# Memory attention on one core: which engine weighs the gathered rows, the order of VectorE's tile, tensor tiles without a loop, and what spectral mixing waits for

## The chip, the cores and the metric

One Trainium2 chip, one core of it. The metric is the device time of one execution in microseconds: the median of the runs, with one further execution recorded by the profiler. TensorE does matmuls, VectorE (DVE in the rows), ScalarE (ACT) and GpSimd (POOL) the rest; SyncE issues plain DMAs.

## The reference

A small image tower in float32 with B = 32 images of 64 x 64. Cut to what matters here:

```python
for i in range(4):                                   # Fourier layers, 32 channels
    x1 = fourier_layer(h, fw[i])                     # rfft2, per-mode 32x32 mixing of 12+12 x 12 modes, irfft2
    x1 = jax.nn.relu(conv1x1(x1, w1_w[i], w1_b[i]))
    h = h + conv1x1(x1, w2_w[i], w2_b[i])
...                                                  # tokens, latent attention, routed FFN, similarity attention
def _pk(x, Wq_pk, pk_keys):                          # product keys: 8 heads, 64 x 64 keys, the best 16 of 4096
    q = (x @ Wq_pk).reshape(b, n, P, HEADS, DIM_KEY).transpose(2, 0, 1, 3, 4)
    sim = jnp.einsum('pbnhd,pkhd->pbnhk', q, pk_keys)
    scores, idx = jax.lax.top_k(sim, PK_TOPK)
    ...
    final_scores, pk_idx = jax.lax.top_k(score, FINAL_TOPK)
    final_indices = jnp.take_along_axis(index, pk_idx, axis=-1)
    return (jax.nn.softmax(final_scores, axis=-1), final_indices)
```

Each token then takes, for each head, the weighted sum of its 16 chosen rows of a key table and a value table (here one table with 128 columns), and attends over the tokens of its image with the results. This last part is called memory attention below.

## The kernel before

**The tower** (function `fourier_layers`, the first third of the time) runs four layers, three in a loop and the last written out. A layer begins with spectral mixing (L487): 12 blocks of 12 modes, each mode two small matmuls from `specf` and `mixf`, copied out by ScalarE and VectorE in turn through a ring of four PSUM banks. Ahead of it TensorE waits for `signed` (the mixing weights, loaded and signed by GpSimd long before) and for `ready`: VectorE, in `small_weights`, makes `w1`, `w2`, `dc` and `hw` (head_now, L834) for the layer once the spectrum of the layer before is complete (`dc_in`, counted up at L709). Mixing reads only `specf` and `mixf`; `w1` is first read by the L494 matmuls behind the mixing, `hw` in the chunks behind those.

**Memory attention** (`memory_attention`, about the second half) walks over 16 tiles of 128 tokens (two images). Of the 8 heads, four (GH) gather: GpSimd issues 64 indirect DMAs a tile (L2128), 16 for each head, each fetching one row of 128 floats for each of the 128 tokens, into `got[:, hd]`, of which there is one for each head. The other four (DENSE) are computed on TensorE over the whole table: 32 steps a tile (STEPS), 8 for each head. In step n TensorE does `masked` (L1802), `scores` of step n+1 (L1797), `marks` of step n+2 (L1787), then extras tied to certain n, then `weighted` (L1811). ScalarE does `exp_scores` (L1823), in some steps two `weigh_row` (L1719: one gathered row times its weight, in place), `penal` (L1817) of step n+2, and extras. Each engine carries out its queue in order, so that a wait holds all that stands behind it.

VectorE's part of tile t is `vector_tile`. It chooses the rows of tile t+1 (`rank_first`, `rank_rest`, `pair_best`, `place_rows`, `weigh_rows` with u = t+2, which posts `rows` and `wts`), makes the counts that TensorE needs for the dense heads (`count_steps`, L1710 to L1713), splits float32 values into three bf16 parts (`split_rest`, `split_low`, with ScalarE's `split_mid` between them), does the softmax of the attention of tile t-1, and sums the gathered rows of tile t: for heads 0 and 1, which ScalarE has weighed, by a reduction (`add_row`, L1727), for heads 2 and 3 by a product and a reduction (`sum_row`, L1734 and L1736). GpSimd's gather of head hd of tile t+1 waits for the rows to be posted and for the slot: the reduction of heads 0 and 1 (`summed`), the product of heads 2 and 3 (`slot_free`).

Tile t's gathered heads enter the attention in tile t+1: `turn_kv` at n = 6 and 8 there. TensorE's tiles 1 to 13 are one loop; tiles 0, 14 and 15 are written out. ScalarE and VectorE loop over pairs of tiles, 1 to 12, and write out the others. In a loop, a wait's value is computed in a register, and `wait_for` adds a semaphore increment to it.

## Time and profile before

| | us |
|---|---|
| median of 3 runs | 2921.27 (2914.54 to 2923.36) |
| profiled execution, device time | 2913.7 |
| its span | 2911.9 |

| engine | busy, share of the span |
|---|---|
| TensorE, matmuls | 2561.6, 88% |
| VectorE | 1745.9, 60% |
| ScalarE | 1372.1, 47% |
| GpSimd | 1165.0, 40% |

The shares are means over unlike stages: GpSimd, at 40% overall, hardly works ahead of the memory attention and is busy in nearly every slice of it. "Issue" in the rows is idle time of an engine that no wait in the profile explains; GpSimd's issues of indirect DMAs have some of it between any two. Idle time in brackets behind a row of a timeline lies just before it and names what ended it.

### The profile page before, as it was taken

To read this page: it belongs to the slowest core of one execution; us is meant where nothing else is said; L and a number is where in the kernel's file an instruction comes from. 1 tells how busy PE (TensorE), PEld (TensorE's weight loads), DVE (VectorE), ACT (ScalarE), POOL (GpSimd) and SP (SyncE) were. 2 spreads that over 40 slices of the span, in tenths; PEclk is the share of its full clock that TensorE was granted. 3 is DMA by queue.
4 is the path that set the end of the run, shared out by engine and by line. 5 is a ranking of instruction groups with operands and counts; after the bars stand their busy time and mean duration, and the time that the engine had idled before them with its cause. 6 is when DMAs were issued, how large, how long until landed. Compare 5 with 4: busy or idle time off the path is not lost.

```text
span 2911.9 us, 65904 instructions
## 1 busy us (share of the span) xinstructions
PE 2561.6 (88%) x23485; PEld 1969.7 (68%) x23741; DVE 1745.9 (60%) x5018; ACT 1372.1 (47%) x2757; POOL 1165.0 (40%) x1069
## 2 busy tenths in 40 slices
PE   7999999999999997559249999999999999999987
PEld 5565756575657434323138888888888888888987
DVE  3433343334333534565779877778787878877843
ACT  0422142214221421234237677666676666776764
POOL 2100010001000000000276777777777777777774
PEclk6999799979997996569569999999999999999998
DMA  2100010001000000000511112111111111121111
GB/s 89 66 0 0 2 66 0 0 2 66 0 0 2 1 0 5 2 0 1 169 50 45 50 50 51 51 50 50 50 51 50 51 51 49 49 52 50 51 50 37
DMA packets 45736, 106.20 MB, mean 36 GB/s; under 512 B 23041, under 2 KB 23361, under 8 KB 44673
## 3 DMA queue, kind: packets, MB, share of 16 engines
q0 software_dynamic: 33792, 69.27, 9.2%
q1 hardware_dynamic: 11633, 32.67, 3.3%
q8 instruction: 209, 3.42, 0.5%
q14 instruction: 102, 0.84, 0.1%
HBM read 101.34 MB, written 0.53 MB: 35 GB/s over the span
## 4 chain that ended last, share of the span: by engine, by line
PE 34%; POOL 7%; issue 5%; DVE 5%; ACT 0%; DMA 0%; SPq 0%; DVEq 0%; POOLq 0%; ACTq 0%; another core or an unknown queue 0%
PE me_bank L1811 13%; PE me_bank L1797 10%; POOL me_got L2128 7%; PE me_bank L1787 3%; PE me_bank L1802 1%; PE me_bank L1860 1%; PE me_bank L1963 1%; PE me_bank L1896 1%; PE me_bank L1833 1%; PE me_bank L1746 1%; PE me_bank L1871 1%; DVE me_places L1711 1%; DVE me_places L1710 1%; PE me_bank L1883 0%; PE me_bank L1847 0%
## 5 line engine op out<-in xcount | busy, mean ns | idle before, releaser
L2128 POOL DMA_INDIRECT me_got<-in_table,me_rows x1024 | 1078.0, 1053 | 325.8 <-issue 311.9
L1811 PE MATMUL me_bank<-me_tab,me_wt 128*128 128x128 f32 x4096 | 587.4, 288 | 16.0 <-ACT me_wt L1823 12.6
L1811 PEld LDWEIGHTS me_bank<-me_tab,me_wt 128*128 128x128 f32 x4096 | 511.4, 196 | 54.9 <-issue 34.5
L1797 PE MATMUL me_bank<-me_split,me_spread 128*128 128x128 bf16 x6144 | 436.7, 222 | 51.0 <-issue 37.9
L1797 PEld LDWEIGHTS me_bank<-me_split,me_spread 128*128 128x128 bf16 x6144 | 395.4, 99 | 69.2 <-issue 4.1
L1823 ACT ACTIVATE me_wt<-me_bank 128x512 f32<-128x512 f32 x512 | 305.7, 597 | 288.1 <-remote 155.2
L1817 ACT ACTIVATE me_penalty<-me_bank,me_threshold 128x512 bf16<-128x512 f32 x512 | 348.6, 681 | 84.9 <-PE me_bank L1787 82.3
L398 POOL TENSOR_SCALAR mixw<-mixw,const 128x4608 f32<-128x4608 f32 x4 | 48.2, 12054 | 627.2 <-DMA mixw<-in_mixw 627.2
L598 PE MATMUL bank<-relu,head_now 128*128 128x512 f32 x512 | 273.2, 626 | 0.0
L606 PEld LDWEIGHTS bank<-const,relu 128*128 128x128 f32 x1536 | 201.7, 192 | 91.8 <-issue 91.8
L1323 POOL MEMSET sa_ones<- 128x1 f32 x1 | 0.1, 99 | 576.7 <-POOLq L1183 576.7
L1787 PE MATMUL me_bank<-me_steps_t,me_spread 128*128 128x128 bf16 x2048 | 201.3, 222 | 1.1 <-ACT me_steps_t L1756 1.1
L606 PE MATMUL bank<-const,relu 128*128 128x96 f32 x1536 | 197.3, 271 | 0.0
L1719 ACT ACTIVATE me_got<-me_got,me_wts 128x128 f32<-128x128 f32 x512 | 174.6, 391 | 11.4 <-DMA me_got<-in_table,me_rows 11.4
L567 PE MATMUL bank<-zt,const 48*64 48x512 f32 x1024 | 144.6, 616 | 23.4 <-DVE qacc L753 7.8
L815 ACT ACTIVATE relu<-bank 128x512 f32<-128x512 f32 x128 | 76.6, 598 | 170.4 <-PE bank L567 170.4
L825 DVE TENSOR_SCALAR relu<-bank 128x512 f32<-128x512 f32 x128 | 88.4, 691 | 109.8 <-PE bank L567 109.8
L598 PEld LDWEIGHTS bank<-relu,head_now 128*128 128x128 f32 x512 | 80.4, 192 | 108.5 <-issue 108.5
L1787 PEld LDWEIGHTS me_bank<-me_steps_t,me_spread 128*128 128x128 bf16 x2048 | 138.8, 99 | 1.4 <-ACT me_steps_t L1756 1.4
L487 PE MATMUL bank<-spec,mixw 64*64 64x32 f32 x2304 | 123.7, 291 | 17.5 <-DVE head_now L834 17.5
L487 PEld LDWEIGHTS bank<-spec,mixw 64*64 64x64 f32 x2304 | 123.3, 223 | 20.4 <-issue 20.4
L812 ACT ACTIVATE mixed_w<-bank 128x384 f32<-128x384 f32 x88 | 79.5, 903 | 117.9 <-PE bank L551 105.0
(323 smaller groups left out, 3889.7 us busy)
## 6 DMA issues: line engine op xcount, KB each, us to landing
mixw<-in_mixw SPq DMA_DIRECT2D x4, 4608.0 KB, 13.7
me_got<-in_table,me_rows POOLq DMA_INDIRECT x1024
me_got<-in_spread SPq DMA_DIRECT2D x1, 2048.0 KB, 7.5
xin<-in_xin SPq DMA_DIRECT2D x1, 896.0 KB
const<-in_const SPq DMA_DIRECT2D x1, 578.5 KB
me_got<-in_table,me_rows_cls POOLq DMA_INDIRECT x32, 2.6
out_h<-h SPq DMA_DIRECT2D x1, 512.0 KB, 4.4
tok_const<-in_tok_const SPq DMA_DIRECT2D x1, 194.0 KB, 2.3
```

Source lines behind the costliest of these rows:

```text
L487: ins = pe.matmul(ring[(j + mem) % 4][rows, B * i:B * i + B], mixf[rows, mode], specf[rows, B * mode:B * mode + B])
L567: ins = pe.matmul(ring[(j + h + PHASE) % 4][o:o + 64, :], cst[r, c:c + 64], zt[r, og])
L598: ins = pe.matmul(qb[i][:, :], hw[:, NQ * k:NQ * k + NQ].rearrange("p q y -> p (q y)"), r[:, k % 4], start=(og == 0), stop=(og == OG - 1))
L606: ins = pe.matmul(yb[og % 2][:, 96 * p:96 * p + 96], r[:, k % 4, 128 * p:128 * p + 128], C(f"fwd_y{i}"), start=(i == 0 and p == 0), stop=( ...
L825: return dve.tensor_scalar(o, i, 0.0, None, ALU.max)
L1719: ins = act.activation(got[:, hd, j, :], got[:, hd, j, :], ACT.Copy, scale=wts[:, side, hd, j:j + 1])
L1787: ins = pe.matmul(bank[MARK[n % 2]][:, 128 * i:128 * i + 128], spread[:, 4 * (n % BATCHES) + i, :], steps_t[:, tokens(n)])
L1797: pe.matmul(bank[DS[n % 2]][:, 128 * i:128 * i + 128], spread[:, 4 * (n % BATCHES) + i, :], split[k][:, tokens(n)], start=(i == 0 and k == ...
L1811: ins = pe.matmul(o, wt[:, n % 2, 128 * i:128 * i + 128], tab[:, d, 4 * b + i, :], start=(b == 0 and i == 0), stop=(b == BATCHES - 1 and i ...
L1817: act.activation(penalty[:, n % 2], bank[MARK[n % 2]][:, :], ACT.Relu, bias=threshold[:, 0:1], scale=-BIG).then_inc(penalty_made, 1)
L1823: act.activation(wt[:, n % 2], bank[DS[n % 2]][:, :], ACT.Exp).then_inc(wt_made, 1)
L2128: pool.indirect_dma_start(got[:, hd, j, :], None, io["table"], bass.IndirectOffsetOnAxis(rows[:, side, hd, j:j + 1], 0)).then_inc(gathered ...
```

## The change

It does four things. (1) ScalarE weighs the gathered rows of all four heads, two rows in steps 1 to 28 and three in steps 29 to 31; `sum_row` is gone, and every head is summed by `add_row`, the last one at the start of the next tile. GpSimd's slots come free with the sums. (2) VectorE's tile is put in another order: `pair_best` before `split_low`, rows placed and posted before the attention's softmax and the sums, the counts after two sums; `inv_z` is copied in `split_rest`. ScalarE's `split_mid` moves from step 10 to 6, its two exponentials for VectorE from step 18 to 16 and 12, and the turning of the probabilities from steps 22 and 23 to 23 and 24. (3) TensorE's tiles 1 to 13 are written out. (4) In the tower, TensorE's mixing waits for the spectrum; the small weights and the head's weights, in four parts, are made by VectorE between its copies of the mixing, and are waited for where they are read.

```diff
             wait_for(m, pe, signed, l + 1)
-            wait_for(m, pe, ready, l + 1)
+            wait_for(m, pe, dc_in, 2 * l + 1)
...
                 j += 2
+            wait_for(m, pe, ready, 2 * l + 1)
             for blk in range(BLOCKS):
                 slot(j)
...
             assert j == HEADPART
+            wait_for(m, pe, ready, 2 * l + 2)
             size = SHORT if last else FULL
...
                     j += 1
+                if me == 1 and blk == 2:
+                    small_weights(e, l)
+                if me == 1 and blk % 2 == 0 and blk >= 4:
+                    head_weights(e, l, (blk - 4) // 2)
             for blk in range(BLOCKS):
...
-                    e.wait_ge(ready, l + 1)
+                    e.wait_ge(ready, 2 * l + 1)
...
+        def small_weights(dve, l):
+            at_l = bass.ds(l, 1)
+            dve.wait_ge(dc_in, 2 * l + 1)
+            dve.tensor_copy(w1[:, :], m["mix1"][:, at_l, :].rearrange("p l o -> p (l o)"))
+            dve.tensor_copy(w2[:, :], m["mix2"][:, at_l, :].rearrange("p l o -> p (l o)"))
+            dve.tensor_scalar(dc[:, 0:1], m["dc1"][:, at_l], float(S), None, ALU.mult)
+            dve.tensor_scalar(dc[:, 1:2], m["dc2"][:, at_l], float(S), None, ALU.mult).then_inc(ready, 1)
+
+        def head_weights(dve, l, part):
+            k = 2 * OG * NQ // 4
+            at = slice(k * part, k * part + k)
+            ins = dve.tensor_tensor(hw[:, at, :], grow(C("eye32"), 1, k),
+                                    grow(m["head_w"][:, bass.ds(l, 1), at].rearrange("p l c -> p (l c)"), 2, 32), ALU.mult)
+            if part == 3:
+                ins.then_inc(ready, 1)
+
...
                 with dve.Fori(0, LAYERS - 1) as l:
-                    small_weights(l)
                     take_layer(dve, dve.tensor_copy, relu, 1, l, False)
-                small_weights(LAYERS - 1)
                 take_layer(dve, dve.tensor_copy, relu, 1, LAYERS - 1, True)
...
-            dve.wait_ge(weighed, 2 * t + hd + 1)
+            dve.wait_ge(weighed, GH * t + hd + 1)
             dve.tensor_reduce(kv[:, hd, :], got[:, hd].rearrange("p j c -> p c j"), AX.X, ALU.add).then_inc(summed, 1)
             dve.wait_ge(summed, GH + GH * t + hd + 1)
-
-        def sum_row(dve, t, hd, side):
-            if not isinstance(t, int) or t > 0:
-                dve.wait_ge(kv_turned, 2 * t)
-            dve.wait_ge(gathered[hd], 16 * TOP * (t + 1))
-            dve.tensor_tensor(prod, got[:, hd], grow(wts[:, side, hd, :], 2, 128), ALU.mult).then_inc(slot_free, 1)
-            dve.wait_ge(slot_free, 2 * t + hd + 1)
-            dve.tensor_reduce(kv[:, hd, :], prod.rearrange("p j c -> p c j"), AX.X, ALU.add).then_inc(summed, 1)
-            dve.wait_ge(summed, GH + GH * t + hd + 1)
-
 
...
         def split_rest(dve, t, f):
             dve.wait_ge(turn_taken, 2 * t + f + 1)
             dve.tensor_tensor(left[:, :], left[:, :], split[0][:, half(f)], ALU.subtract).then_inc(rest1, 1)
-
-        def split_mid(act, t, f):
-            act.wait_ge(rest1, 2 * t + f + 1)
-            act.activation(split[1][:, half(f)], left[:, :], ACT.Copy).then_inc(mid_part, 1)
-
-        def split_low(dve, t, f):
-            dve.wait_ge(mid_part, 2 * t + f + 1)
-            dve.tensor_tensor(split[2][:, half(f)], left[:, :], split[1][:, half(f)], ALU.subtract).then_inc(low_part, 1)
             if not isinstance(t, int) or t > 0:
                 dve.wait_ge(dense_taken, DENSE * (t - 1) + HALF * f + HALF)
             g = GH + HALF * f
             dve.tensor_copy(inv_z[:, HALF * f:HALF * f + HALF], total[:, g:g + HALF]).then_inc(inv_ready, 1)
             dve.wait_ge(inv_ready, 2 * t + f + 1)
+
+        def split_mid(act, t, f):
+            act.wait_ge(rest1, 2 * t + f + 1)
+            act.activation(split[1][:, half(f)], left[:, :], ACT.Copy).then_inc(mid_part, 1)
+
+        def split_low(dve, t, f):
+            dve.wait_ge(mid_part, 2 * t + f + 1)
+            dve.tensor_tensor(split[2][:, half(f)], left[:, :], split[1][:, half(f)], ALU.subtract).then_inc(low_part, 1)
...
         def vector_tile(dve, t, side, choose_next=True, attend=True):
             u = t + 2
+            if attend:
+                add_row(dve, t - 1, GH - 1)
             if choose_next:
                 link = rank_first(dve, u)
             split_rest(dve, t, 1)
             if choose_next:
                 rank_rest(dve, u, link)
+                pair_best(dve, u)
             split_low(dve, t, 1)
             if choose_next:
-                pair_best(dve, u)
+                link = place_rows(dve, u)
+                weigh_rows(dve, u, link, 1 - side)
             if attend:
                 attend_shift(dve, t - 1)
-            if choose_next:
-                link = place_rows(dve, u)
+            add_row(dve, t, 0)
             if attend:
                 attend_scale(dve, t - 1)
+            add_row(dve, t, 1)
             if choose_next:
-                weigh_rows(dve, u, link, 1 - side)
                 for d in range(DENSE):
                     count_steps(dve, u, d)
-            add_row(dve, t, 0)
-            if choose_next:
                 split_rest(dve, t + 1, 0)
-            add_row(dve, t, 1)
+            add_row(dve, t, 2)
             if choose_next:
                 split_low(dve, t + 1, 0)
-            sum_row(dve, t, 2, side)
             if attend:
                 attend_add(dve, t - 1)
-            sum_row(dve, t, 3, side)
...
                 if attend:
-                    if n == 22:
+                    if n == 23:
                         if ahead:
                             wait_for(m, pe, sim_ready, 2 * t + 6)
                         turn_probs(pe, t - 1, 0, b)
-                    if n == 23:
+                    if n == 24:
                         if ahead:
                             wait_for(m, pe, sim_ready, 2 * t + 7)
                         turn_probs(pe, t - 1, 1, a)
...
                 exp_scores(act, t, n)
-                if 6 <= n < 22:
-                    for j in range(2 * n - 12, 2 * n - 10):
-                        weigh_row(act, t, j // TOP, side, j % TOP)
+                if n >= 1:
+                    first = 2 * n - 2 + max(0, n - 29)
+                    for j in range(first, first + (3 if n >= 29 else 2)):
+                        if j < GH * TOP:
+                            weigh_row(act, t, j // TOP, side, j % TOP)
                 if n + 2 < STEPS:
...
-                if n == 10:
+                if n == 6:
                     split_mid(act, t, 1)
...
-                if n == 18:
-                    if attend:
-                        exp_attend(act, t - 1)
-                    if choose_next:
-                        exp_weights(act, t + 2)
+                if n == 16 and attend:
+                    exp_attend(act, t - 1)
+                if n == 12 and choose_next:
+                    exp_weights(act, t + 2)
                 if attend:
-                    if n == 22:
+                    if n == 23:
                         take_probs(act, t - 1, 0, b)
-                    if n == 23:
+                    if n == 24:
                         take_probs(act, t - 1, 1, a)
...
         def gather(pool, t, side):
             wait_for(m, pool, posted, t + 1)
             for hd in range(GH):
-                if hd < 2:
-                    wait_for(m, pool, summed, GH * t + hd + 1)
-                else:
-                    wait_for(m, pool, slot_free, 2 * t + hd - 1)
+                wait_for(m, pool, summed, GH * t + hd + 1)
...
                 tensor_tile(pe, 0, attend=False)
-                with pe.Fori(1, TILES - 2) as t:
+                for t in range(1, TILES - 2):
                     tensor_tile(pe, t)
                 tensor_tile(pe, TILES - 2, ahead=False)
                 tensor_tile(pe, TILES - 1, ahead=False, more=False)
...
-                dve.engine_nop().then_inc(summed, GH)
+                dve.engine_nop().then_inc(summed, GH - CH_HEADS)
...
+                    dve.tensor_tensor(prod, got[:, GH - CH_HEADS + i], grow(wts_cls[:, i, :], 2, 128), ALU.mult).then_inc(summed, 1)
+                    dve.wait_ge(summed, GH - CH_HEADS + i + 1)
                     dve.tensor_reduce(kv[:, i, :], prod.rearrange("p j c -> p c j"), AX.X, ALU.add).then_inc(cls_summed, 1)
...
                 vector_tile(dve, TILES - 1, 1, choose_next=False)
+                add_row(dve, TILES - 1, GH - 1)
                 attend_shift(dve, TILES - 1)
```

## Rows read from the trace of the kernel before

**Rows 1.** Windows view, tile 7: busy us of PE, PEld, DVE, ACT, POOL; clock; DMA.
```profile
2103.00:2190.00 87.00, 82.28 (x938) 74.85 (x954) 70.71 (x253) 59.64 (x127) 67.79 (x64) 0.97 0.20 50
```

**Rows 2.** Waits of TensorE from 1500 us on: us in total, times, longest.
```profile
PE me_bank L1797 <- issue: 37.9, 14, 3.7
PE me_bank L1746 <- issue: 16.4, 12, 2.3
```

**Rows 3.** Windows view of L1811 alone, just behind a jump: busy us, PEclk.
```profile
1663.50:1668.50 5.00, 2.18 (x10) 2.05 (x10) 0.54 0.20 52
```

**Rows 4.** Timeline of ScalarE: first exp of tiles 1, 2, 7, 14, 15.
```profile
1575.47 0.60 ACT L1823 ACTIVATE me_wt<-me_bank 128x512 f32<-128x512 f32 x1 [0.56 <-remote]
...
1660.38 0.60 ACT L1823 ACTIVATE me_wt<-me_bank 128x512 f32<-128x512 f32 x1 [3.66 <-remote]
...
2103.35 0.60 ACT L1823 ACTIVATE me_wt<-me_bank 128x512 f32<-128x512 f32 x1 [4.06 <-remote]
...
2714.86 0.60 ACT L1823 ACTIVATE me_wt<-me_bank 128x512 f32<-128x512 f32 x1 [0.54 <-remote]
...
2793.93 0.60 ACT L1823 ACTIVATE me_wt<-me_bank 128x512 f32<-128x512 f32 x1 [0.48 <-remote]
```

**Rows 5.** Page and line view of the gather issues: ns min/median/max, first and last, idle.
```profile
L2128 POOL DMA_INDIRECT me_got<-in_table,me_rows x1024 | 1078.0, 1053 | 325.8 <-issue 311.9
...
L2128 POOL DMA_INDIRECT me_got<-in_table,me_rows x1024: 943/947/2940, 1475.4 to 2878.0; - x171
...
  DVE me_kv L1727: 13.6, 4
```

**Rows 6.** Timelines of GpSimd and VectorE: issues beside VectorE's product.
```profile
1574.21 1.92 POOL L2128 DMA_INDIRECT me_got<-in_table,me_rows  x1 [0.30 <-issue]
...
2183.58 2.29 DVE L1734 TENSOR_TENSOR me_work<-me_got,me_wts 128x2048 f32<-128x2048 f32 x1
...
2183.76 2.93 POOL L2128 DMA_INDIRECT me_got<-in_table,me_rows  x1 [0.30 <-issue]
...
2862.04 1.90 POOL L2128 DMA_INDIRECT me_got<-in_table,me_rows  x1 [0.31 <-issue]
```

**Rows 7.** Lines view, 1560 to 2800 us: the similarities on TensorE, 13 tiles.
```profile
L1963 PE MATMUL me_bank<-me_fold,me_xtile 64*128 64x512 f32 x52 | 29.2, 641 | 0.0
```

**Rows 8.** Timeline of ScalarE, tile 14, step 18 and the start of 20.
```profile
2761.09 0.60 ACT L1823 ACTIVATE me_wt<-me_bank 128x512 f32<-128x512 f32 x1
2761.58 0.68 ACT L1719 ACTIVATE me_got<-me_got,me_wts 128x128 f32<-128x128 f32 x2
...
2762.74 0.63 ACT L1914 ACTIVATE me_probs<-me_probs 128x520 f32<-128x520 f32 x1
...
2763.46 0.59 ACT L1823 ACTIVATE me_wt<-me_bank 128x512 f32<-128x512 f32 x1
...
2765.52 0.60 ACT L1823 ACTIVATE me_wt<-me_bank 128x512 f32<-128x512 f32 x1 [0.31 <-remote]
```

**Rows 9.** Timeline of VectorE, tile 7: the rows are posted.
```profile
2158.53 0.22 DVE L1701 TENSOR_TENSOR me_rows<-me_picked,me_first_row 128x64 uint32<-128x64 f32 x1
```

**Rows 10.** Timeline at the start of layer 1, then the page's mixing group.
```profile
324.61 6.61 PE L529 MATMUL bank<-mixed,w_now 128*128 128x384 f32 x20
...
331.73 0.22 DVE L709 TENSOR_SCALAR spec<-spec,dc_now 32x32 f32<-32x32 f32 x1
...
335.50 1.78 PE L487 MATMUL bank<-spec,mixw 64*64 64x32 f32 x29 [4.28 <-DVE head_now L834]
...
L487 PE MATMUL bank<-spec,mixw 64*64 64x32 f32 x2304 | 123.7, 291 | 17.5 <-DVE head_now L834 17.5
```

**Rows 11.** Timelines at the end: last gather issue, product and reduction of head 3.
```profile
2878.01 0.95 POOL L2128 DMA_INDIRECT me_got<-in_table,me_rows  x1 [0.31 <-issue]
...
2880.58 2.29 DVE L1734 TENSOR_TENSOR me_work<-me_got,me_wts 128x2048 f32<-128x2048 f32 x1 [6.22 <-DMA me_got<-in_table,me_rows]
2882.91 3.61 DVE L1736 TENSOR_REDUCE me_kv<-me_work 128x128 f32<-128x2048 f32 x1
```

23 lines of the change are left out of this document (6 added, 17 removed).

## The prediction

> **What bounds the kernel now.** I read the page's slices first: the last half of the span is the memory attention, 16 tiles in a row. One tile of it by the windows view [rows 1]: in 87 us the matmuls are busy 82.3, VectorE 70.7, ScalarE 59.6, GpSimd 67.8. TensorE looks like the bound, so the waits view comes next [rows 2]: TensorE waits for hardly anything but "issue", 37.9 us at L1797 and another 16.4 at L1746. The tensor loop goes back 12 times, and these are the long ones. After a jump the granted clock of a 5 us window is 0.54 [rows 3], nearly all of it at the lower of the two levels (1.2 of 2.4 GHz), and 10 L1811 matmuls fit in, where 8 belong to each 2.06 us step. So a jump costs 3.1 + 1.4 us of standing still and some 2 us of half speed.
>
> The starts of steps on ScalarE, one exp per step (32 steps a tile), give the pace [rows 4]: from tile 2 (1660.38) to tile 14 (2714.86), 1054.5 / 12 = 87.9 us a tile; tile 14, written out behind the loop, takes 2793.93 - 2714.86 = 79.1.
>
> Then a second stream, easily overlooked because its 1.05 us issues show as 68 of 87 us: GpSimd. It never stands still for long [rows 5]. Its 1024 gather issues take 947 ns at the median and 1053 at the mean [rows 5], each after 311.9 / 1024 = 0.305 us of its own sequencer; it waits for VectorE only 13.6 us in all. From 1475.4 to 2878.96 (2878.01 and 0.95 of the last) it is a stream without gaps. 64 x (0.947 + 0.305) = 80.1 us a tile is its floor; 1024 x (1.053 - 0.947) = 108 us are stretches. [rows 6] shows where these come from: an issue of 2.93 us beside VectorE's product L1734. Taking over all issues the one VectorE operation that overlaps most, 31 long issues lie beside a product, the first at 1574.21 and the last at 2862.04 (1.92 and 1.90 us), 45.9 us over 0.947 together; the other 62 us lie mostly beside the bf16 products of count_steps and place_rows. So GpSimd's pace is 80.1 + 108/16 = 87 us: both streams stand at 87 to 88, and a change must help both.
>
> [...]
>
> **The change, part by part.**
> Tensor tiles written out: 12 jumps go, with gaps and half-speed stretches. Tile 14 is the sample: 79.1 us [rows 4]. It lacks the similarities of a later tile, 29.2 us over 13 tiles, 2.2 each [rows 7]. So straight-line TensorE needs at most 79.1 + 2.2 = 81.3 us a tile; waits of its own that tile 14 holds I leave in. Its waits are on constants instead of registers, so what the register waits cost is out of it too. The code gets 13 tiles long; tile 14 shows no fetch gap. The Trainium skill (Runtime: NRT & Kernel Launch, "Instruction fetch mechanics") says that a taken branch breaks the sequential prefetch; the trace agrees with 3.1 us per jump. The jumps of ScalarE and VectorE every second tile stay; ScalarE's was hidden by TensorE's. Bounds: nothing, to 3.1 us, five times. I take 2 (it has one step's cover), 0.8 us a tile.
>
> ScalarE weighs 64 rows instead of 32. A step takes the longer of TensorE's time, 2765.52 - 2763.46 = 2.06 for a plain one, and ScalarE's own sum. By starts [rows 8]: exp 0.49, two rows and the penalty 2762.74 - 2761.58 = 1.16, so 1.65, then whatever else. Two rows fit in a plain step with 0.31 to spare, three (steps 29 to 31) with 0.02. Where a step is full, the row pair costs 0.3: step 1 (+0.2), step 6 with split_mid moved in (+0.3), step 25 (+0.3), two probs steps (nothing), and step 18 gets 0.31 back: its two exponentials, 0.72 together, leave (2.37 to 2.06). Sum +0.5. TensorE with ScalarE: 81.3 + 0.5 + 0.8 = 82.6 us a tile.
>
> VectorE: two products of 2.29 us go. split_mid moves from step 10 to 6 and split_low behind pair_best, so VectorE's wait for it in front of pairing goes. New order, from a tile's first exp T: last row of the tile before 3.7 (its weights end at about T - 1), rank_first to T + 5, split_rest with the inv_z copy now in it (it waits for take_dense at ScalarE's step 1, T + 5 to 6; the whole ranking is queued behind it), ranking to T + 19, pairing to T + 28. ScalarE's exp_weights, moved from step 18 to 12, needs that, at about T + 31: 3 us of slack, behind it all of ScalarE. Rows posted at T + 40; in tile 7 they come at 2158.53, with T = 2103.35: T + 55 [rows 4, 9]. add_row 0, 1, 2 then end at about T + 45, 51, 72, head 3 at T' + 3; the first two count_steps, which TensorE's step 25 (T + 63) waits for, at T + 60. VectorE's sum stays near 66 us. It bounds nothing.
>
> GpSimd: slot hd of tile t+1 may start once add_row(t, hd) is done; in an unbroken stream at its pace it wants the slots at T + 65, 86, 107 and 128: 20 to 45 us of slack each, so no waits. The 45.9 us of product stretches go, and the 13.6 us of waits but for four usual gaps, 12.4. Pace 80.1 + 62/16 = 84.0, above TensorE's 82.6. **GpSimd becomes the sole bound**, nearly from the start: head 0 of tile 1, gathered from 1475.4 + 84 on, is there at about 1581, and TensorE begins that tile at 1575.47 [rows 4] and wants it a step later. ScalarE, in order, will wait for gathers at steps 1, 9, 17 and 25, and TensorE behind it: some 1 to 3 us a tile.
>
> Mixing weights: TensorE waits for head_now once a layer, 17.5 us idle in all [rows 10]; it will wait for the spectrum only. Layer 1: spectrum ready at 331.95, TensorE starts at 335.50, 3.55 later [rows 10]. Where no jump lies ahead (first and last layer) I take 2.6 of that, the weights' five operations. In layers 1 and 2 a jump follows its own last matmul (331.22 [rows 10]): by the 3.1 us of the memory loop it could start at 334.3 plus its register waits, by none at 332.0; I take 1.9 gained, bounds 0.6 and 3.5. Sum 2 x 2.6 + 2 x 1.9 = 9.0, bounds 6 and 12. The weights move into VectorE's share of the mixing: at most 0.8 us at a time, beside blocks of 123.7 / 48 = 2.6 us [rows 10] of which its own copy fills a quarter. Free; without that cover 12 us.
>
> **The sum**, in the time of the profiled execution: last gather issued 2878.96 - 45.9 - 12.4 - 9.0 = 2811.7. It lands 1.6 later (2880.58, when the product that waited for it starts [rows 11]): 2813.3. Then a longer tail than now: ScalarE has 16 rows of head 3 to weigh in steps 25 to 31. Step 26's exp comes at +1.6, then steps of 2.1, 3.0, 3.0, 2.1, 2.1 and the last rows: +15.2; add_row 3.7: +18.9, 2832.2. Before, product and reduction took 5.9 (to 2886.52 [rows 11]). The rest of the last tile is unchanged: 2911.9 - 2886.5 = 25.4. Span 2857.6. The execution took 1.8 more than its span, 2913.7: 2859.4. The median of the runs shown, 2921.27, lies 7.6 above the profiled one: **2867 us**, 1.9% less.
>
> **The rivals.**
> (1) Stretches stay. VectorE still has the count_steps products, and GpSimd meets other operations where it met L1734. Against: the quiet 1.25 us issues beside L1727. If all 45.9 stay: 2913. Chance 0.05, with "half stays" (2890) inside the next case's range.
> (2) TensorE and ScalarE become the bound after all. The waits for gathers let TensorE stand, and standing 3 us was followed by clock 0.54 [rows 3], which costs some 2 us: 82.6 + 2 = 84.6 a tile; with ScalarE's jumps at their upper bound, 3.1 x 5 / 13 instead of 0.8, 85. Then 1.0 x 15 = 15 us on top: 2882, and what VectorE adds by coming late at step 12 comes on that. Chance 0.2.
> (3) Slower than before. ScalarE's wait at step 12 closes a ring: VectorE starts a tile with add_row after ScalarE's step 31, and ScalarE's step 12 waits for VectorE's pairing. It decides when a tile passes 84.0 + (2921 - 2867)/15 = 87.6 us: from 85, 2.6 us of stall at step 12, so VectorE 5.6 us later than my T + 28. At 90 us a tile: 2957. Against: VectorE's wait for split_mid, which lay in this stretch, goes. 0.04.
> (4) Fewer collisions: with VectorE's tile in another order the 62 us halve, pace 82.1. GpSimd's end would be 31 earlier, but TensorE's 82.6 holds the tiles: 15 x 1.4 = 21 less, 2846. Chance 0.13.
> The forecast itself: 0.58.
>
> **Numbers.** The range takes in the bounds of the tower (3 either way), the jump of ScalarE, half of case (4) and case (2): 2838 to 2895. Outside it: (1) in full, (3), the worst of (2), the best of (4). A measurement of this kernel tells 0.3%, 9 us, from no change: faster than 2912 in nearly all of the forecast, (2) and (4), 0.92; within 9 us 0.04; slower 0.04.
>
> **What would show it.** Right: no "issue" idle on matmuls in the memory stage; GpSimd's issues without a stretch above 2 us, mean about 1.01 us, last issue near 2812; ScalarE waiting for gathers 1 to 3 us a tile, mostly at steps 25 and 1; tiles of 84 us from exp to exp; mixing starting within 2 us of L709. Wrong: ScalarE's exp of weights waiting for VectorE; GpSimd waiting for add_row; TensorE waiting for neither, with tiles over 84.

## The result and the profile after

| | kernel before | changed kernel |
|---|---|---|
| median of 4 runs each, us | 2917.97 (2914.54 to 2923.36) | **2834.59** (2827.93 to 2835.68) |
| ratio to before | | 0.9709, interval 0.9692 to 0.9725 |
| profiled execution, us | 2913.7 | 2834.21 |
| its span, us | 2911.9 | 2832.4 |
| mixing of the last layer (576 matmuls, L487), us | 30.94 | 16.99 |
| gather stream, first issue to the end of the last, us | 1475.4 to 2878.96 | 1460.2 to 2788.37 |

The change makes the kernel 2.9% faster. The forecast was 1.9% (2867), with a range that ended at 2838, and the measured time lies below it. So the sign and the bound were foreseen, and the size was missed by 32 us.

The page of the changed kernel, its chain of work that ended last (shares of the span) and then the groups that matter (columns: count, busy us, mean ns, idle before and its releaser):

```profile
POOL 37%; issue 12%; PE 1%; DVE 1%; DMA 0%; ACT 0%; POOLq 0%; SPq 0%; DVEq 0%; ACTq 0%
...
L2125 POOL DMA_INDIRECT me_got<-in_table,me_rows x1024 | 1016.4, 993 | 312.0 <-issue 312.0
L1811 PE MATMUL me_bank<-me_tab,me_wt 128*128 128x128 f32 x4096 | 575.1, 284 | 42.4 <-ACT me_wt L1823 42.3
...
L1729 ACT ACTIVATE me_got<-me_got,me_wts 128x128 f32<-128x128 f32 x1024 | 349.1, 393 | 51.3 <-DMA me_got<-in_table,me_rows 51.3
```

The chain is GpSimd's gather issue (L2125) and the gaps of its own sequencer behind each issue; nothing else has a share above 1%. The stream waits for nobody: its idle time is all "issue", where [rows 5] had 13.6 us of waits for VectorE. ScalarE's weighing (L1729) now waits for gathers, and TensorE (L1811) waits for ScalarE behind it.

The same group in the line view (ns min/median/max, first and last start, idle, who waited):

```profile
L2125 POOL DMA_INDIRECT me_got<-in_table,me_rows x1024: 940/945/1902, 1460.2 to 2787.4; - x171
its engine sat idle before it (us, times) until:
  issue: 312.0, 1024
who waited for it (us, times):
  ACT me_got L1729: 51.3, 30
```

The 2.9 us issues of [rows 6] are gone; the longest is 1.9 us.

First exps of tiles 2 and 14 on ScalarE, as in [rows 4], and the windows view of two tiles, 7 and 8 (columns as in [rows 1]):

```profile
1649.37 0.60 ACT L1823 ACTIVATE me_wt<-me_bank 128x512 f32<-128x512 f32 x1 [0.67 <-remote]
...
2644.24 0.60 ACT L1823 ACTIVATE me_wt<-me_bank 128x512 f32<-128x512 f32 x1 [0.31 <-remote]
```
```profile
2063.60:2147.80 84.20, 79.25 (x922) 72.53 (x939) 65.04 (x250) 66.85 (x159) 64.70 (x65) 0.98 0.21 52
2147.80:2229.70 81.90, 80.05 (x958) 73.39 (x971) 67.67 (x250) 67.01 (x159) 62.40 (x65) 1.00 0.21 53
```

A tile takes (2644.24 - 1649.37) / 12 = 82.9 us, against 87.9 before. ScalarE's busy time went from 59.6 [rows 1] to 67 us and VectorE's from 70.7 to 65 to 68: neither is near the tile.

The part that I had not foreseen lies 550 us earlier. Windows view of the last layer's mixing alone (busy us of PE, PEld; granted clock), first the kernel before, then the changed one:

```profile
914.50:922.00 7.50, 7.47 (x141) 7.50 (x142) 0.50 0.01 2
922.00:930.00 8.00, 8.00 (x156) 8.00 (x154) 0.50 0.01 4
```
```profile
912.00:920.00 8.00, 7.50 (x258) 7.53 (x259) 1.00 0.02 4
920.00:928.00 8.00, 8.00 (x282) 8.00 (x279) 1.00 0.02 4
```

In 8 us, 156 matmuls at clock 0.50 (1.2 GHz) before and 282 at 1.00 (2.4 GHz) after. The timelines just ahead of it, before and after (start, length, engine, line; idle before and its releaser in brackets):

```profile
911.51 0.22 DVE L709 TENSOR_SCALAR spec<-spec,dc_now 32x32 f32<-32x32 f32 x1
...
914.53 0.75 PE L487 MATMUL bank<-spec,mixw 64*64 64x32 f32 x10 [3.54 <-DVE head_now L834]
```
```profile
912.18 0.22 DVE L715 TENSOR_SCALAR spec<-spec,dc_now 32x32 f32<-32x32 f32 x1
...
912.50 2.70 PE L487 MATMUL bank<-spec,mixw 64*64 64x32 f32 x86 [0.83 <-DVE spec L715]
```

TensorE stood 3.54 us there and now stands 0.83. It keeps the upper level through the whole mixing, which is 13.95 us shorter. The mixings of layers 0 and 1 still take 30.93 us, that of layer 2 takes 29.43: it begins at the upper level and falls to the lower one 1.85 us in.

### The profile page after: what moved, and what is told of

It is laid out like the page before. It is cut to its first block, busy times and chain, and to the rows that moved or that the text cites. A ratio compares the mean times of both kernels' runs of the same rounds, so it can differ in the third digit from the quotient of the medians.

```text
span 2832.4 us, 63834 instructions
## 1 busy us (share of the span) xinstructions
PE 2514.2 (89%) x23485; PEld 1927.1 (68%) x23741; DVE 1685.3 (60%) x4998; ACT 1489.9 (53%) x3269; POOL 1102.7 (39%) x1069
## 4 chain that ended last, share of the span: by engine, by line
POOL 37%; issue 12%; PE 1%; DVE 1%; DMA 0%; ACT 0%; POOLq 0%; SPq 0%; DVEq 0%; ACTq 0%
POOL me_got L2125 36%; POOL me_got L2156 1%; DMA me_causal<-in_causal 0%; PE me_bank L1896 0%; PE me_bank L1811 0%; DVE me_kv L1737 0%; PE me_bank L2168 0%; PE me_bank L1003 0%; PE me_bank L1797 0%; PE me_bank L1860 0%; DMA me_got<-in_table,me_rows 0%; POOLq L145 0%; PE me_bank L1871 0%; PE me_bank L1883 0%; POOLq L147 0%
## 5 line engine op out<-in xcount | busy, mean ns | idle before, releaser
L2125 POOL DMA_INDIRECT me_got<-in_table,me_rows x1024 | 1016.4, 993 | 312.0 <-issue 312.0
L1811 PE MATMUL me_bank<-me_tab,me_wt 128*128 128x128 f32 x4096 | 575.1, 284 | 42.4 <-ACT me_wt L1823 42.3
L1811 PEld LDWEIGHTS me_bank<-me_tab,me_wt 128*128 128x128 f32 x4096 | 500.1, 192 | 76.2 <-ACT me_wt L1823 46.8
L1729 ACT ACTIVATE me_got<-me_got,me_wts 128x128 f32<-128x128 f32 x1024 | 349.1, 393 | 51.3 <-DMA me_got<-in_table,me_rows 51.3
L1737 DVE TENSOR_REDUCE me_kv<-me_got 128x128 f32<-128x2048 f32 x64 | 237.2, 3707 | 100.4 <-ACT me_got L1729 99.3
L398 POOL TENSOR_SCALAR mixw<-mixw,const 128x4608 f32<-128x4608 f32 x4 | 47.7, 11927 | 628.9 <-DMA mixw<-in_mixw 628.9
L569 PE MATMUL bank<-zt,const 48*64 48x512 f32 x1024 | 144.8, 618 | 23.9 <-DVE qacc L775 7.9
L737 DVE COPY mixed_w<-bank 128x384 f32<-128x384 f32 x64 | 51.5, 805 | 133.0 <-PE bank L553 133.0
```

The lines of the kernel that those rows point to most:

```text
L569: ins = pe.matmul(ring[(j + h + PHASE) % 4][o:o + 64, :], cst[r, c:c + 64], zt[r, og])
L1729: ins = act.activation(got[:, hd, j, :], got[:, hd, j, :], ACT.Copy, scale=wts[:, side, hd, j:j + 1])
L1737: dve.tensor_reduce(kv[:, hd, :], got[:, hd].rearrange("p j c -> p c j"), AX.X, ALU.add).then_inc(summed, 1)
L1811: ins = pe.matmul(o, wt[:, n % 2, 128 * i:128 * i + 128], tab[:, d, 4 * b + i, :], start=(b == 0 and i == 0), stop=(b == BATCHES - 1 and i ...
L2125: pool.indirect_dma_start(got[:, hd, j, :], None, io["table"], bass.IndirectOffsetOnAxis(rows[:, side, hd, j:j + 1], 0)).then_inc(gathered ...
```

## The experiments

"The changed kernel" means the kernel after the change. Times are medians. One thing blurs differences of a few us: the stage ahead of the first mixing takes more or less time from one execution to the next (last section), so I give, beside the time, when the first mixing starts in the profiled execution; in the changed kernel that is 51.0.

**1. The tiles of the tensor engine back in their loop.**

```diff
-                for t in range(1, TILES - 2):
+                with pe.Fori(1, TILES - 2) as t:
```

> The changed kernel with TensorE's tiles 1 to 13 back in a loop, all else as changed. Theory (two streams, the slower sets the tile): TensorE with its jumps needs about 88 us a tile against 82.9 now, so GpSimd gets waits for VectorE again and the time is 2835 + 12 x 5.2 = about 2897 us. Rival (the gather stream alone set the time before and the writing out did little): at most 2845 us, tiles of 83 us, jumps hidden in the waits for gathers.

Measured: 2879.44 (2873.68 to 2893.2), ratio to before 0.9882 (0.9854 to 0.9909); first mixing at 42.7. Tiles take 87 to 89 us. So the written-out tiles are worth 45 us by the medians, in the presence of the rest (55 in the two profiled executions, counted from the first mixing on): my forecast was 62, the rival at most 10. The stream ends at 2824.5 in place of 2788.4 although it starts 9.7 us sooner: GpSimd is not the bound here, TensorE's loop is.

**2. The kernel before with written-out tiles, and nothing else.** The same line of the diff, the other way round, in the kernel before.

> The kernel before with only TensorE's tiles written out. Theory (two streams): TensorE would be free to run 81 to 82 us a tile, but GpSimd stays at 87 because VectorE's products still stretch its issues; only its 12.4 us of waits go, so 2918 - 12 = about 2905 us, mean issue still about 1050 ns. Rival (TensorE's stream set the time, the gathers follow it): 2918 - 12 x 6.4 = about 2841 us.

Measured: 2916.91 (2910.89 to 2923.39), ratio 1.0004 (0.9992 to 1.0016): nothing, where I expected some 12 us and the rival 77. GpSimd's waits for VectorE fell only from 13.6 to 9.1 us and its issues took 2 us more, so its stream takes 1400.5 us where it took 1403.6.

**3. The weighing alone.** The changed kernel with the tiles in their loop (as in 1) and the old wait of the mixing (as in 5). This leaves parts (1) and (2) of the change, the weighing and the new order of VectorE's tile. No run has one of the two without the other.

> The kernel before with only the first of the three parts of the change: ScalarE weighs every gathered row and the rows are posted first, while TensorE's tiles run in their loop and the mixing waits for all of VectorE's weights. Theory (the parts shift or lengthen separate stretches: the mixing's part is a shift of 22.3 us, measured by its own run, on top of the run with the loop, 2879.4): 2879.4 + 22.3 = 2901.7, so the weighing alone brings 16 of the 83 us, with tiles of 88 to 89 us. Rival (without the written-out tiles the weighing brings its full 40 to 46 us, the run with the loop having lost them to something else): 2875. Third (it brings nothing alone): 2915 or more.

Measured: 2913.85 (2904.23 to 2919.73), ratio 0.9991 (0.9976 to 1.0007): the third case, nothing. Its difference to run 1, 34 us, is more than the mixing's 22. In the profiled executions it is 29.4 us, of which 11 lie ahead of the first mixing, which starts at 53.9 here and at 42.7 there; 3 of these 11 are the wait of the first mixing itself. The sum 2879.4 + 22.3 took no account of that first stage.

The first lines of the chains that ended last, of run 2 and then of run 3:

```profile
POOL 34%; issue 11%; DVE 4%; PE 2%; DMA 0%; ACT 0%; SPq 0%; POOLq 0%; DVEq 0%; ACTq 0%; another core or an unknown queue 0%
```
```profile
PE 41%; POOL 5%; issue 4%; DVE 1%; DMA 0%; ACT 0%; SPq 0%; POOLq 0%; ACTq 0%; DVEq 0%
```

Without the jumps, GpSimd with its stretches is the bound. Without the product stretches, TensorE with its jumps is. The waits of run 3 from 1500 to 2850 us (us in total, times, longest) say the same:

```profile
POOL me_got L2125 <- DVE me_kv L1737: 42.3, 12, 6.2
...
PE me_bank L1802 <- issue: 37.3, 12, 3.4
```

GpSimd now waits 42.3 us for slots, 12 times, as often as TensorE's loop jumps: what the stretches gave back turned into a wait. With the old wait of the mixing, the two parts form a square:

| | VectorE's products, old order | ScalarE weighs all rows, new order |
|---|---|---|
| tiles in a loop | 2918.0 | 2913.9 |
| tiles written out | 2916.9 | 2856.9 |

By the medians each alone is worth nothing that can be measured, and together they are worth 61 us. The profiled executions, counted from the first mixing on, take 2865.9 (before), 2861.1 (written out), 2854.3 (weighing) and 2801.2 us (both): 5 and 12 alone, 65 together. One execution each can't tell 5 us from nothing, but by either count the two are worth far more together than the sum of each alone.

**4. Two products a tile put back.**

```diff
+        def spare_product(dve, t, n, side):
+            ins = dve.tensor_tensor(prod, tab[:, 0, 0:TOP, :], grow(wts[:, side, 2 + n, :], 2, 128), ALU.mult)
+            ins.then_inc(spare, 1)
+            dve.wait_ge(spare, 2 * t + n + 1)
```

(called where the old products stood: one ahead of `attend_add`, one at the end of the tile, both behind the sum of head 2.)

> The changed kernel, with two products of 16 rows a tile put back into VectorE's queue at the old places, of the old size and operands; their results are thrown away (ScalarE still weighs every row, so nothing waits for them). Theory (a product holds GpSimd's gather issue up, and the issue stream sets the time): the products' stretches come back, 45.9 us by the kernel before, the stretches go from 47.7 to about 94 us, the mean issue from 0.99 to about 1.04 us, and the time from 2834.6 to 2880. Rival (the other engines set the pace of a tile, and the stream has room that takes the stretches in): 2845 or less, with the same stretches. Second rival (VectorE's busy time, and not the collision, cost the kernel before its time): GpSimd's issues have no stretch above 2 us beside the products, and VectorE's waits of others grow.

Measured: 2868.32 (2867.27 to 2879.62), ratio 0.9828 (0.9806 to 0.985), where I expected 2880. The page's group (time of the issues, and the idle time before them):

```profile
L2133 POOL DMA_INDIRECT me_got<-in_table,me_rows x1024 | 1056.4, 1032 | 312.1 <-issue 311.8
```

1056.4 - 1016.4 = 40.0 us more of issue, and the stream takes 1454.7 to 2822.9 = 1368.2 us where it took 1328.2: 40.0 more. (The median moved 34; the first mixing starts at 42.9 here, 8 us sooner.) So a stretch goes into the end of the stream one for one, and there are no waits to swallow it. By overlaps (what an issue takes beyond its usual time, put down to the VectorE operation that it overlaps most, as in the prediction), 31 issues beside a product carry 43.2 us, where the kernel before had 45.9; the first counting operation carries 3.3 us less than in the changed kernel. The theory holds; the rival of room in the stream falls.

**5. All the layer's weights again ahead of the mixing.**

```diff
-            wait_for(m, pe, dc_in, 2 * l + 1)
+            wait_for(m, pe, ready, 2 * l + 2)
...
+            if me == 1:
+                small_weights(e, l)
+                for part in range(4):
+                    head_weights(e, l, part)
```

> The changed kernel, but VectorE makes all the layer's weights ahead of the mixing again and TensorE waits for them. Theory (clock): the last layer's mixing falls back to the lower granted clock, 0.50, and takes 31 us instead of 17, because TensorE stands some 3.5 us ahead of it; with the 2.7 and about 1.5 us lost in each layer the time is 2835 + 14 + 7 = about 2856 us. Rival (the clock in that mixing has another cause, as where it lies in time): mixing stays at 17 us and the time is about 2842 us.

Measured: 2856.86 (2855.98 to 2861.08), ratio 0.9802 (0.9786 to 0.9818), 22.3 us above the changed kernel. The last mixing is long again, as the first three were all along (30.93, 30.93, 30.41, 30.94), with 3.75 us of standing ahead of the last. As expected: some 9 us are the standing itself, summed over the four mixings, and 15 are the clock; the spans of the two profiled executions differ by 22.7.

**6. Only some of the weights ahead of the mixing**, in two sizes: the small ones, and the small ones with two of the head's four parts. In both the mixing waits for `ready`, 2l + 1.

```diff
+            if me == 1:
+                small_weights(e, l)
...
-                if me == 1 and blk == 2:
-                    small_weights(e, l)
```

> The changed kernel, but the mixing of a layer waits for the small weights (four short copies, about 1 us), which VectorE now makes ahead of the mixing, while the head's weights stay inside it. TensorE thus stands about 1 us longer ahead of each layer's mixing: 1.8 us in place of 0.83 ahead of the last layer's. Theory one (any standing of that length costs the last layer its full granted clock): its mixing goes from 17.0 back to 30.9 us, and the time from 2834.6 to 2834.6 + 13.9 + 4 = 2852. Theory two (it takes the longer standing of 3.5 us that the kernel before had there): the last mixing stays at 17.0 us, and the time is 2834.6 + 4 = 2838. Third (the granted clock goes by something else than the standing ahead of the mixing): the last mixing lies anywhere between, as layer 2's 29.4 us.

> The changed kernel, with the small weights and two of the four parts of the head's weights (0.69 us each) made ahead of the mixing, which waits for them: TensorE should stand 1.34 + 1.4 = 2.7 us ahead of the last layer's mixing, between the 1.34 us after which its 576 small matmuls ran at the full granted clock and the 3.5 us after which they ran at half. If the standing ahead decides, this run narrows it: 17.0 us of mixing or 30.9. Rival (something else decides, the standing only shifts it): a value between, as in layer 2 of the run with the tower written out, where the mixing began at the full granted clock after 0.83 us of standing and lost it 5 us later. Time 2836 with the clock kept, 2850 without.

Measured: 2834.2 (2824.03 to 2848.84), ratio 0.9698 (0.9672 to 0.9724), with the small ones alone; 2847.34 with the two parts more (one run). TensorE's timelines at the start of the last mixing, in this order:

```profile
912.29 1.90 PE L487 MATMUL bank<-spec,mixw 64*64 64x32 f32 x59 [1.34 <-DVE dc_now L723]
```
```profile
913.02 6.26 PE L487 MATMUL bank<-spec,mixw 64*64 64x32 f32 x113 [2.54 <-DVE dc_now L725]
```

Behind 1.34 us of standing the mixing takes 16.99 us; behind 2.54 us it takes 30.93. So theory one of the first run (any longer standing loses the level) falls, and the second narrows the point: 0.83 and 1.34 us kept the upper level in this place, 2.54 and 3.54 lost it. The mixings of layers 1 to 3 in all thirteen profiled executions say the same: behind 2.54 to 4.48 us of standing the level fell in 29 of 29, between 2.0 us ahead of the mixing and 2.6 us into it, and the mixing took 28.8 to 30.9 us; behind 0.83 or 1.34 us it held in 9 of 10. The tenth is in the next run.

**7. TensorE's layers written out as well.**

```diff
-                with pe.Fori(0, LAYERS - 1) as l:
+                for l in range(LAYERS - 1):
```

> The changed kernel with TensorE's tower layers written out too, so that no jump lies ahead of mixing in layers 1 and 2. Theory (clock): TensorE then stands under 1 us there too, the granted clock stays 1.00 and both mixings take 17 us instead of 31 and 29: 2 x 13 to 14 plus 2 x 2 for the jumps, 2835 - 31 = about 2804 us. Layer 0's mixing stays at 31 us, since the stretch ahead of it works little. Rival (clock falls in the mixing of small matmuls anyway unless something else changes): only the jumps go, 2831 us.

Measured: **2792.22** (2787.04 to 2809.86), ratio 0.958 (0.9554 to 0.9606): 42 us under the changed kernel, where I expected 31, and the fastest complete kernel of this study. Without its jump TensorE stands only 0.83 us ahead of every mixing but the first. Layers 1 and 3 are mixed in 16.99 us each, against 30.93 and 16.99. But layer 2 takes 28.65. Windows of its mixing, and of the last layer's (busy PE, PEld; clock):

```profile
598.00:601.00 3.00, 2.55 (x88) 2.58 (x89) 1.00 0.02 5
601.00:604.00 3.00, 3.00 (x67) 3.00 (x64) 0.54 0.02 5
604.00:607.00 3.00, 3.00 (x61) 3.00 (x60) 0.50 0.00 0
...
879.00:882.00 3.00, 2.96 (x102) 2.99 (x103) 1.00 0.02 5
882.00:885.00 3.00, 3.00 (x110) 3.00 (x107) 1.00 0.00 0
```

Both begin at the upper level after the same 0.83 us, on the same program; one falls to the lower level 2.8 us into the mixing and stays there, the other doesn't. So, in these runs, only mixings behind a short standing kept the upper level, and a short standing was not enough. What decides between the two isn't settled. Of the 37.8 us between the two profiled spans, 14.7 are the mixings of layers 1 and 2, 4.4 the standings ahead of them and 1.3 the start of the first mixing. Some 13 more lie in layers 0 to 2 outside their mixings; I didn't take them apart.

**8. Fewer gathers.**

```diff
-        def gather(pool, t, side):
+        def gather(pool, t, side, rows_each=12):
...
-                for j in range(TOP):
+                for j in range(rows_each):
```

> The changed kernel, gathering only 12 of the 16 rows of a head from the second tile on (rows 12 to 15 of tiles 1 to 15 are left out: ScalarE weighs what stood there before, so the result is not the reference's). The stream then takes 48 x (0.993 + 0.305) = 62 us of a tile and can't be the bound; what is left is the pace of TensorE and ScalarE, which the prediction put at 81.3 to 82.6 us a tile beside 82.9 measured in the changed kernel. Forecast: 82.0 a tile, 2834.6 - 14 x 0.9 - 2 = 2820 (2808 to 2830). Rival one (the stream was far below the others' pace, they lose nothing by it): 82.9 a tile, 2832 or more. Rival two (the others' pace has much room below the stream): 78 a tile, 2765.

Measured: 2777.04 (2771.37 to 2782.36), ratio 0.951 (0.9492 to 0.9528), below my forecast of 2820 by 43 us. First exps of tiles 2 and 14, and the waits from 1500 to 2700 us:

```profile
1631.72 0.60 ACT L1823 ACTIVATE me_wt<-me_bank 128x512 f32<-128x512 f32 x1 [0.67 <-PE me_bank L1802]
...
2589.86 0.60 ACT L1823 ACTIVATE me_wt<-me_bank 128x512 f32<-128x512 f32 x1 [0.31 <-PE me_bank L1802]
```
```profile
POOL me_got L2125 <- DVE me_kv L1737: 235.8, 15, 18.9
```

GpSimd now waits 235.8 us for slots, and its rows' landing holds ScalarE up only 2.2 us in all. What is left is the pace of TensorE and ScalarE: (2589.86 - 1631.72) / 12 = 79.85 us a tile, 79.1 for the odd ones and 80.6 to 81.0 for tiles 2, 4, 6, 8 and 10, which end with ScalarE's jump. I had put the pace at 81.3 to 82.6. The jumps come to some 0.6 us a tile in it, where I had 0.8. The last exp of all comes at 2741.5, where it came at 2803.5 in the changed kernel. Of these 62 us 37 are the twelve tiles (my forecast had 13), 10 lie ahead of the first tile (8 of them ahead of the first mixing, at 42.9 here), 8 in tiles 0 and 1 and 8 in tiles 14 and 15.

**9. A small reduction of 0.7 us ahead of each step's counting.**

```diff
+            dve.tensor_reduce(junk[:, 0:4], tab[:, 0, 0:4, :], AX.X, ALU.add)
```

> The changed kernel, with one small reduction on VectorE (about 0.7 us, its result unused) ahead of the four counting operations of each step, which shifts these against GpSimd's issues. Theory (what an operation of VectorE costs an issue depends on where in the issue it falls): the stretches' sum, 47.7 us, moves by 8 us or more either way, with the counting lines' part of 23.5 us moving most. Rival (each operation costs its own length of stretch, wherever it falls): counting's part stays within 2 us of 23.5, and the added reduction brings a part of its own, so the sum only grows. Time 2825 to 2850 by the first, 2840 to 2855 by the second.

Measured: 2831.24 (one run). The stretches, by overlaps, are 48.9 us against 47.7, with the four counting lines at 25.5 against 24.9. My theory of the place in the issue asked for 8 us or more in the sum, and that forecast fails. The rival held in its first half for the sum, and not in its second: the added reduction brings no stretch of its own. Within the sum the place does count: the first counting operation went from 12.8 to 7.5 us and the second from 4.2 to 9.2. That the reduction cost nothing pointed to the kind of operation:

**10. Counting with one input.**

```diff
-            link(dve.tensor_tensor(spot, grow(at, 2, KEYS), grow(key_grid[:, :, :], 1, 2), ALU.is_equal))
-            link(dve.tensor_tensor(spot, spot, grow(ranks[:, d], 2, KEYS), ALU.mult))
-            link(dve.tensor_tensor(places[:, :, 0:8], places[:, :, 0:8], places[:, :, 8:16], ALU.add))
+            link(dve.tensor_reduce(junk[:, 0:64], places[:, 0:64, :], AX.X, ALU.add))
+            link(dve.tensor_reduce(junk[:, 0:64], places[:, 64:128, :], AX.X, ALU.add))
+            link(dve.tensor_reduce(junk[:, 0:36], places[:, 0:36, :], AX.X, ALU.add))
```

> The changed kernel, with the first three of the four counting operations of each step (1.2, 1.2 and 0.7 us on VectorE, each with two inputs) replaced by reductions of the same lengths, which read one input; the counts of the dense heads are thereby left out, so the result is not the reference's. Theory (only an operation of VectorE with two inputs holds GpSimd's issue up; in the changed kernel the reductions of a row sum, 3.7 us each, 63 of them, stretch issues by 1.5 us in all, while the counting lines stretch them by 24.9): the stretches' sum falls from 47.7 to about 24 us, the gather stream shortens by the same, and the time goes from 2834.6 to 2811; a little later if TensorE and ScalarE (79.9 us a tile in the run with fewer gathers) get in the way. Rival (any operation of VectorE of that length does it, and the sum of a row is an exception by its place): stretches stay at 45 to 50 us and the time at 2832 to 2837.

Measured: 2798.04 (2797.14 to 2804.22), ratio 0.9597 (0.9577 to 0.9617), where I expected 2811 and stretches of about 24 us. VectorE's groups, first of the changed kernel and then of this run, each from the first to the last gather, and this run's issue:

```profile
L1720 DVE TENSOR_TENSOR me_places<-me_posb,me_key_grid 128x2048 bf16<-128x2048 bf16 x60 | 73.5, 1225 | 6.1
```
```profile
L1721 DVE TENSOR_REDUCE me_junk<-me_places 128x64 f32<-128x1024 bf16 x60 | 73.2, 1220 | 6.1
...
L2126 POOL DMA_INDIRECT me_got<-in_table,me_rows x1024 | 989.1, 966 | 312.0 <-issue 311.4
```

The busy time is the same, 73.5 and 73.2 us, and the issues are 1016.4 - 989.1 = 27.3 us shorter; the stream, 1458.2 to 2759.0, is 27.4 shorter. By overlaps the stretches fall from 47.7 to 22.0. The span is 30.0 us shorter; of the median's 36.6, the 7 beyond that are within what the first stage does to a few runs. So the two-input operations stretch issues and one-input reductions of the same length don't. The reductions also write far less (36 to 64 numbers a partition instead of up to 2048), and no run has a one-input operation with a large output beside an issue: that the inputs and not the output do it isn't separated.

## Why the prediction was right, and where it was wrong

The mechanism held, and the time came out below the range because terms of the sum were wrong. Two steps failed most: the term "the other 62 us stay" (49 were left), and the mixing's new wait priced by its standing alone, with the clock of the matmuls behind it left out (15.5 us). A third is the 7.6 us added from the profiled execution to the median.

**Both streams stood at 87 to 88, and a change must help both: right**, and stronger than I wrote it. Runs 2 and 3 give nothing each by the medians, 61 us together.

**GpSimd becomes the sole bound: right.** Chain, waits and run 4 show it. Most signs that I named came: no "issue" idle on TensorE's products, no issue above 2 us, ScalarE waiting for gathers (51.3 us in 30 waits, 3 us a tile, 37.9 of them at step 25), no wait of exp_weights for VectorE. Others missed: the last issue is at 2787.4 instead of 2812, the tiles take 82.9 instead of 84, and the mixings of layers 1 and 2 start 2.2 and 2.4 us behind the spectrum's last operation, where I had "within 2 us". Rivals (1), (2) and (3) didn't come. Rival (4), fewer collisions, came in part, with a limit on it that was wrong.

**The product stretches, 45.9 us: right.** Run 4 put 40.0 us back.

**"The other 62 us stay": mis-sized.** 1024 x (0.993 - 0.945) = 49 us are left. By the same overlaps as in the prediction, the first counting operation went from 23.9 to 12.8 us (the second from 3.5 to 4.2), and the two operations on the attention's probabilities (L1910, L1922) from 5.7 to nothing. Pace 82.9 instead of 84.0. Of the 17.1 us by which the stream, 1328.2 us, is shorter than my 2811.7 - 1466.4 = 1345.3, 13.7 are this, 2.0 are the median issue of 0.945 instead of 0.947, and 1.4 are the last waits for VectorE. I had the case at 0.13, and capped it at TensorE's 82.6 us a tile. Why counting costs less in the new order isn't shown: shifting it by 0.7 us (run 9) moved its stretches from one of its operations to another and left the sum.

**TensorE with ScalarE, 82.6 us a tile: too high**; run 8 shows 79.85. What failed is the sample: tile 14 of the kernel before [rows 4] takes 79.1 us and held a wait of 1.5 us for gathers ("waits of its own that tile 14 holds I leave in"), where in run 8 it takes 77.2; I added 2.2 us for the similarities on top. It cost nothing in the main sum, since GpSimd was above it, but it made rival (2) too likely and held rival (4) at 2846.

**Mixing waits only for the spectrum, 9.0 us: the standing was right, its effect was left out.** Ahead of the four mixings TensorE stands 2.96, 1.36, 1.11 and 2.71 us less, 8.1 in all, within the bounds of 6 to 12. But the last mixing also ran at twice the granted clock: 13.95 us, and 1.5 in layer 2. Two of the facts were before me: half clock behind a jump [rows 3], and 291 ns for each of the 2304 mixing matmuls [rows 10]. I never asked at which level these 291 ns were. Run 5 takes this away (22.3 us), and runs 6 show that a longer standing loses it.

**The preamble** of the profiled execution took 5 us longer than that of the one before (first mixing at 51.0 instead of 46.0, though TensorE stood 3 us less ahead of it), so 8 us against the change. The last section shows what took them: a product of VectorE held up for 9.27 us instead of 0.94, which no part of the change touches. The stream starts 8.1 + 13.95 + 1.5 - 8 = 15.6 us sooner by these parts, 15.2 as measured, 9.0 as forecast.

**The end of the last tile: right.** The last row sum ends 2808.49 - 2788.37 = 20.1 us behind the last issue, forecast 2832.2 - 2811.7 = 20.5. The whole tail is 44.0 us, forecast 45.9:

```profile
2787.43 0.94 POOL L2125 DMA_INDIRECT me_got<-in_table,me_rows  x1 [0.30 <-issue]
...
2804.82 3.67 DVE L1737 TENSOR_REDUCE me_kv<-me_got 128x128 f32<-128x2048 f32 x1 [5.90 <-ACT me_got L1729]
```

**From the span to the median: mis-sized.** I added 1.8 and the 7.6 us by which the median of the runs stood above the profiled execution. That offset wasn't a property to carry over: the changed kernel's median lies 2.2 us above its profiled span, not 9.4. The profiled execution of the kernel before had the short first stage (first mixing at 46.0, where the same tower in run 2 has 53.5), which would account for it; this was luck, and no run tests it.

The account of the miss: 6.2 (stream starts sooner) + 17.1 (stream shorter) + 1.9 (tail) + 7.2 (median) = 32.4 us, which is 2867 - 2834.6. The range was too narrow because it held neither a term for the clock of the tower nor the full case (4). The first stage enters twice and nearly cancels: 7.2 us of the miss by the median, if the reading above is right, and 8 us the other way by the start of the stream. What is left is, above all, the shorter stream, 17.1, and the clock, 15.5.

## What to carry to other kernels

When two streams have the same pace, price each part of a change against the square of both, as here: two parts worth nothing alone and 61 us together; and measure the pace of the second stream by starving the first, not from a tile that may hold its waits. Whenever a change shortens or lengthens a standing of TensorE, look up at which of the two levels the matmuls behind it run now: the standing was worth 8 us here, and the clock behind it 15. Before VectorE work is placed beside a stream of GpSimd's issues, count its two-input operations that an issue can start in, not its busy time.

## What the runs showed of the hardware

**Two inputs against one.** Timelines of GpSimd and VectorE in the changed kernel, tile 8:

```profile
2182.25 1.68 POOL L2125 DMA_INDIRECT me_got<-in_table,me_rows  x1 [0.30 <-issue]
2184.23 0.94 POOL L2125 DMA_INDIRECT me_got<-in_table,me_rows  x1 [0.30 <-issue]
...
2187.98 0.94 POOL L2125 DMA_INDIRECT me_got<-in_table,me_rows  x1 [0.30 <-issue]
2189.23 0.95 POOL L2125 DMA_INDIRECT me_got<-in_table,me_rows  x1 [0.30 <-issue]
2190.48 0.94 POOL L2125 DMA_INDIRECT me_got<-in_table,me_rows  x1 [0.30 <-issue]
```
```profile
2181.89 1.22 DVE L1680 TENSOR_TENSOR me_places<-me_second_place,me_numbers 128x1024 bf16<-128x1024 f32 x1
...
2184.09 1.22 DVE L1682 TENSOR_REDUCE me_picked<-me_places 128x64 f32<-128x1024 bf16 x1
...
2188.40 0.70 DVE L1910 TENSOR_TENSOR me_probs<-me_probs,me_mx 128x520 f32<-128x520 f32 x1
2189.02 3.70 DVE L1737 TENSOR_REDUCE me_kv<-me_got 128x128 f32<-128x2048 f32 x1
```

The issue that starts inside L1680 (two inputs) ends 0.82 us after it, at 2183.93 against 2183.11; in [rows 6] it is 0.82 as well (2186.69 against 2185.87). The issue beside the equally long reduction L1682 and those inside the 3.7 us row sum take their usual 0.94 to 0.95. Over the whole stream the 63 row sums, 233.6 us of VectorE, overlap stretches of 1.5 us; the 15 operations L1680, 18.2 us, overlap 10.6.

What counts is which of the two starts first. The issue of 2187.98 had run for 0.42 us when the two-input L1910 began, and took its usual 0.94. Over the changed kernel, 250 issues started more than 0.05 us inside a two-input operation that had more than 0.13 us left, and all of them ended 0.81 to 0.83 us behind it; the 56 issues that had begun ahead of a two-input operation of 0.6 us or more took 0.94 to 0.95.

The Trainium skill (GPSIMD Engine Reference, "1. Specifications") says that GpSimd's memory ports contend with VectorE's instructions in a two-port mode or with two inputs in SBUF; the traces and run 10 agree for two inputs. The 0.82 us are this trace's.

**It goes the other way, too.** In the first stage of the changed kernel, timelines of GpSimd and of VectorE:

```profile
20.86 11.93 POOL L398 TENSOR_SCALAR mixw<-mixw,const 128x4608 f32<-128x4608 f32 x1 [13.98 <-DMA mixw<-in_mixw]
```
```profile
23.46 9.27 DVE L338 TENSOR_TENSOR pick_x<-const,lift_x 88x768 f32<-88x768 f32 x1
```

VectorE's product of 88x768 elements took 9.27 us and ended when GpSimd's operation did, at 32.7 and 32.8. In the kernel before it began at 20.11, 0.3 us ahead of GpSimd's, and took 0.94:

```profile
20.11 0.94 DVE L338 TENSOR_TENSOR pick_x<-const,lift_x 88x768 f32<-88x768 f32 x1
```

GpSimd's operation waits for the landing of `in_mixw`. In nine of the thirteen profiled executions the product came second and took 9.1 to 9.6 us, and the first mixing started at 49.7 to 53.9; in the other four it came first and took 0.94, and the first mixing started at 42.7 to 46.0. Copies out of banks on VectorE weren't held: in the changed kernel, 77 copies of 48x192 elements that started inside the L398 operations took 0.35 us each, as they do elsewhere. This race may make part of the spread within each kernel's runs, some 8 us of 5 to 25; that was read from profiles, not tested.

**The clock of small matmuls.** In the last layer, the 576 matmuls of 64x32 ran at the upper level for 17 us behind 0.83 and 1.34 us of standing, and at the lower one for 31 us behind 2.54 us or more. Once, with 0.83 us, the level was lost 2.8 us in. Where a mixing runs at the lower level, its back-to-back matmuls didn't bring the upper one back before it ended, in all 43 such mixings of the thirteen executions. The 1.5 us gained in layer 2 of the changed kernel come from its start: the level fell only 1.85 us into the mixing, behind 3.17 us of standing.
